# Windowed attention on one core: the output matrix on quarters of the PE array with one place for its waits, the values on the two column halves

## The diff under test

In `values`, each pair of windows was one stationary operand of 128 columns (two windows padded to 64 tokens), multiplied into all 128 partitions of `v_ps`. Now each window is a stationary operand of its own, of 64 columns, and its product goes to partitions 0 to 63 or 64 to 127. In `output`, each of the four products (two halves `h` of the rows, two halves `c` of the columns of the result) had a stationary operand of 64 x 128. Now it is two products with 64 x 64. The wait for `y_added` counts both residual halves of the octet before, and stands with the wait for `o_copied` ahead of the first matmul, followed by a `nop`.

```diff
@@ values
                 for b in range(PAIRS):
                     slot = w + 4 * (b % HALF) + 2 * (b // HALF)
-                    pair = [part[j][:, slot:slot + 2, :].rearrange("p w t -> p (w t)") for part in (xh, xl)]
-                    last = split_products([v_ps[:, b * MID:(b + 1) * MID]], [pair], [(w_hi[2][:, :], w_lo[2][:, :])])
+
+                    pair = [[part[j][:, slot + a, :] for part in (xh, xl)] for a in range(2)]
+                    last = split_products([v_ps[PAD * a:PAD * (a + 1), b * MID:(b + 1) * MID] for a in range(2)],
+                                          pair, [(w_hi[2][:, :], w_lo[2][:, :])] * 2)
                 last.then_inc(v_done, 1)
@@ output
                 pe.wait_ge(o_copied, RING * g + n + 1)
+                if n > 0:
+                    pe.wait_ge(y_added, 2 * (RING * g + n))
+                pe.nop(nofuse=True)
                 half = QCOL // 2
                 for c in range(2):
-                    for h in range(2):
-                        if c == 0 and n > 0:
-                            pe.wait_ge(y_added, 2 * (RING * g + n - 1) + h + 1)
-                        rows = slice(PAD * h, PAD * (h + 1))
-                        last = nc.tensor.matmul(y_ps[h][:, c * half:(c + 1) * half], woT[rows, :],
-                                                ot[n % 2][rows, c * half:(c + 1) * half], start=True, stop=True)
-                        if c == 1:
-                            last.then_inc(y_done, 1)
+                    for m in range(2):
+
+                        for h in range(2):
+                            rows, outs = slice(PAD * h, PAD * (h + 1)), slice(MID * m, MID * (m + 1))
+                            last = nc.tensor.matmul(y_ps[h][outs, c * half:(c + 1) * half], woT[rows, outs],
+                                                    ot[n % 2][rows, c * half:(c + 1) * half], start=True, stop=True)
+                            if c == 1 and m == 1:
+                                last.then_inc(y_done, 1)
```

## The computation

```python
Q, K, V = (_conv1x1(xp, w) for w in (wq, wk, wv))            # wq, wk, wv: 64 x 128
Qw, Kw, Vw = (to_win(Q), to_win(K), to_win(V))               # [windows, 49, 64]
attn = softmax(einsum('nqc,nkc->nqk', Qw, Kw) * mid ** -0.5)
ow = einsum('nqk,nkc->nqc', attn, Vw)                        # back to [B, 64, H, W]
y = _conv1x1(ow, wo)                                         # wo: 128 x 64
inv = bn_gamma / sqrt(bn_var + eps)
x = x + y * inv + (bn_beta - bn_mean * inv)
```

## Where the time went without the edit

| | us |
|---|---|
| median of 3 runs | 2424.06 (2421.43 to 2429.48) |
| the profiled execution, its own time | 2426.58 |
| its span in the trace | 2424.8 |
| granted TensorE clock, mean | 0.991 |
| PE busy | 2290.8 (94%) |
| PEld (weight load) busy | 1733.9 (72%) |
| DVE busy | 1974.4 (81%) |
| ACT busy | 1948.9 (80%) |
| POOL busy | 1660.7 (68%) |
| DMA, mean | 252 GB/s |

### Its profile

The page is one execution under the profiler, slowest core; times in us unless marked ns, Lnnn a source line. Parts: engine busy times, 40 slices in busy tenths (PEclk is TensorE's granted clock), DMA queues, the critical chain, the costliest instruction groups (busy, mean ns, idle before and its releaser), DMA issues.

```text
span 2424.8 us, 139444 instructions
## 1 busy us (share of the span) xinstructions
PE 2290.8 (94%) x57351; PEld 1733.9 (72%) x57351; DVE 1974.4 (81%) x4342; ACT 1948.9 (80%) x3077; POOL 1660.7 (68%) x1546
## 2 busy tenths in 40 slices
PE   0499999999999999999999999999999999999998
PEld 0277777777777777777777777777777777777776
DVE  8878888888888888888887888888888888866666
ACT  0388878888788887888888888888878888888886
POOL 1377767677677776777766777667767677677775
PEclk9999999999999999999999999999999999999999
DMA  9667766677667776777766777667767777455552
GB/s 340 248 240 270 272 258 260 255 269 271 248 261 274 278 277 240 267 268 274 271 255 256 278 271 272 253 260 271 272 257 267 266 278 272 168 183 186 185 185 107
DMA packets 110779, 611.25 MB, mean 252 GB/s; under 512 B 13088, under 2 KB 13408, under 8 KB 110688
## 3 DMA queue, kind: packets, MB, share of 16 engines
q1 hardware_dynamic: 110688, 610.42, 67.3%
HBM read 404.85 MB, written 205.52 MB: 252 GB/s over the span
## 4 chain that ended last, share of the span: by engine, by line
PE 91%; issue 4%; DVE 2%; ACT 1%; POOL 1%; DMA 0%; ACTq 0%; DVEq 0%; SPq 0%; POOLq 0%
PE qk_ps L679 23%; PE y_ps L760 18%; PE v_ps L679 16%; PE pt_ps L687 12%; PE qk_ps L747 11%; PE sc_ps L729 10%; DVE moments L376 1%; ACT qk L597 0%; DVE stats L474 0%; POOL xl L279 0%; ACT pt L608 0%; DMA xs<-x_dram 0%; POOL xh L285 0%; ACT xn L588 0%; ACT ot L624 0%
## 5 line engine op out<-in xcount | busy, mean ns | idle before, releaser
L292 POOL TENSOR_TENSOR pnorm<-prob,rinv 128x392 f32<-128x392 f32 x512 | 432.2, 844 | 674.2 <-DVE rinv L416 674.2
L279 POOL TENSOR_TENSOR xl<-xn,xh 128x784 f16<-128x784 f32 x512 | 834.6, 1630 | 0.6
L427 DVE SCALAR_TENSOR_TENSOR os<-y_ps,bias,xs 128x392 f32<-128x392 f32 x1024 | 628.5, 614 | 19.3 <-PE y_ps L760 12.9
L365 DVE BATCH_NORM_STATS2 stats<-st 128x392 f32 (+1 forms) x992 | 543.5, 557 | 4.4 <-DMA st<-x_dram 4.3
L397 DVE TENSOR_REDUCE smax<-sc_ps 128x8 f32<-128x392 f32 x512 | 289.2, 565 | 314.8 <-PE sc_ps L729 301.1
L588 ACT ACTIVATE xn<-xs,gn 128x784 f32<-128x784 f32 x428 | 467.1, 1092 | 63.2 <-issue 63.2
L285 POOL CAST xh<-xn 128x784 f16<-128x784 f32 x512 | 438.4, 856 | 78.9 <-ACT xn L588 78.9
L624 ACT ACTIVATE ot<-qk_ps 128x392 f32<-128x392 f32 x512 | 270.7, 529 | 270.0 <-PE qk_ps L747 270.0
L760 PE MATMUL y_ps<-ot,woT 64*128 64x196 f32 x4096 | 483.5, 355 | 0.9 <-DVE os L427 0.9
L597 ACT ACTIVATE qk<-qk_ps 128x784 f32<-128x784 f32 x512 | 421.6, 823 | 77.1 <-PE qk_ps L679 24.3
L679 PEld LDWEIGHTS v_ps<-w_hi,xh 128*128 128x128 f16 x4096 | 358.0, 98 | 166.3 <-issue 166.3
(11 more groups left out here) (78 smaller groups left out, 3182.9 us busy)
## 6 DMA issues: line engine op xcount, KB each, us to landing
xs<-x_dram SPq DMA_DIRECT2D x256, 784.0 KB, 5.3
out_dram<-os SPq DMA_DIRECT2D x256, 784.0 KB, 3.7
st<-x_dram SPq DMA_DIRECT2D x248, 784.0 KB, 6.7
id_sb<-ident_dram SPq DMA_DIRECT2D x1, 64.0 KB, 4.2
wo_sb<-wo_dram SPq DMA_DIRECT2D x2, 32.0 KB, 3.6
wq_sb<-wq_dram SPq DMA_DIRECT2D x1, 32.0 KB, 5.5
wk_sb<-wk_dram SPq DMA_DIRECT2D x1, 32.0 KB, 5.1
wv_sb<-wv_dram SPq DMA_DIRECT2D x1, 32.0 KB, 4.7
```

Of the source, the lines that this page charges most:

```text
L279: nc.gpsimd.tensor_tensor(slots(xl[j], w), windows(xn[j], w), slots(xh[j], w), ALU.subtract).then_inc(xl_ready, 1)
L292: nc.gpsimd.tensor_tensor(pnorm[n % 2][:, :, 0:TOK], prob[n % 2][:, :, :], rinv[n % 2][:, :].unsqueeze(2).to_broadcast([P, PAIRS, TOK]), A ...
L365: ins = nc.vector.bn_stats(stats[:, strip, c, :], st[slot][:, c * QCOL:(c + 1) * QCOL])
L427: nc.vector.scalar_tensor_tensor(po, y_ps[h][:, 0:QCOL].rearrange("p (i c) -> p i c", i=WIN), bias[:, :], px, ALU.add, ALU.add).then_inc(y ...
```

## Forecast, written ahead of the run

The prediction took TensorE as the bound: two joins save 0.19 us a round, the values' slower pace adds 0.09, so -0.10 us times 512 = -51 us, giving 2373 us, range 2310 to 2450.

## On the chip

Faster: a run takes 3.4% less time than it did.

| | before | after |
|---|---|---|
| median | 2424.31 us (4 runs, 2421.43 to 2429.48) | 2342.21 us (4 runs, 2340.88 to 2344.21) |
| ratio | | 0.966, 95% interval 0.9642 to 0.9678 |
| span of the profiled execution | 2424.8 us | 2340.3 us |
| granted TensorE clock, mean | 0.991 | 0.989 |

The change takes away 82 us, 3.4%. The page after: busy time and instructions, the chain's shares by engine, then the groups of the output, the values and their weight loads.

The account below looks back on a forecast made before the run.

Parts of the forecast that it names:

- The join of projection and values: First values matmul starts 0.26 us after the last projection pair, pairs every 0.17; equal column halves save 0.09 us a round.
- the head of the argument: Kernel bound by TensorE (matmuls 94% of span, 91% of the chain), so changes in its own order are nearly all on the path.
- The join of attend and output: Output's first pair takes 0.27 us, the next two 0.165 each; quarters in both stages save 0.10 us a round.
- the prediction's case for slower: Values cost attend's 19 ns each (+0.21 us), only the 0.09 us ahead of them is saved: 2485 us; chance of slower 0.23.
- The values' pace: In values, 48 instructions at 16.5 ns take 0.79 us instead of 0.70: 0.09 us more a round.
- The merged waits: Output's stricter single wait costs nothing: the residual ends 1.1 us ahead of the output's start.
- The two terms of the values: 0.09 us a round saved at the join ahead of values, 0.09 us added by their 48 instructions.

## Review

### Why the prediction was right in direction and range, and wrong on where the gain came from

**The main cause.** TensorE works in rounds, one for each of 512 octets of windows, and its stages cut the 128 x 128 array differently: row halves are two pieces of 64 x 128, quarters four of 64 x 64. Going from quarters to row halves stops the stream of work, and the change takes away that stop, between attend (on quarters) and the output (on row halves before). Before, the output's first weight load started 0.146 us after the last attend product had started, and its second pair of matmuls 0.27 us after its first. With the output on quarters too, its loads start while attend's products are still being started. From attend's last start to the end of the output it was 0.148 + 0.865 us in the median round and is 0.009 + 0.818: 0.186 us less of the round's 0.189, and 0.186 x 512 = 95 us. The output's change by itself ran in 2344.24 us against 2425.43 (ratio 0.9663), the full change in 2342.21 (ratio 0.966). That the switch is what costs, and not the size of the operands, is shown by a kernel with one half of the output on row halves and the other on quarters: 2511.73 us against 2424.21, slower than with no quarters at all. Which property of the cut counts, the rows, the columns, or that a new piece overlaps several old ones, no run separates. The Trainium skill, page "TensorEngine Tiling (Array Packing)", section "Key Properties", says that changing the tiling mode, and not just the tile, drains the engine. These runs agree as far as they show it: there is a stop at both switches, 0.15 us ahead of the first load behind attend and 0.23 us of idle weight loading at the second switch inside the output.

**The join of projection and values: right in size, wrong in worth.** The prediction took 0.09 us off each round for it; the projection's stage fell by 0.098 us. But the time didn't move: with only the values' change the kernel took 2426.27 us against 2425.43 (ratio 0.9998). The step that failed stands at the head of the argument: that what changes in TensorE's own order is nearly all on the path, because the matmuls are busy for 94% of the span. Attend writes where the projection has written (`qk_ps`), so it waits for ScalarE's copy of the projection. From the last projection product: 0.372 us until the copy starts, 0.823 us of copy, 0.256 us until attend, 1.451 us together. Before the change that distance was 1.471 us. So of all that values and scores might save, 0.020 us a round could count. Not even that was left: with the wait in front of it, attend's products start over 0.464 us instead of 0.447, and from the last projection product to attend's last it was 1.917 us before and is 1.916 after. One copy after the change:

```profile
1205.63 0.82 ACT L597 ACTIVATE qk<-qk_ps 128x784 f32<-128x784 f32 x1
```

The copy ends at 1206.45 and attend starts at 1206.71. The prediction has no copy in it, and the profile before gave little reason to look for one: attend's group there has 21.4 us of waiting for it, in 16 waits.

```profile
L747 PE MATMUL qk_ps<-pt,vt 49*64 49x49 f32 x16384 | 345.3, 221 | 23.6 <-ACT qk L597 21.4 <-ACT pt L608 1.5 <-issue 0.6
```

A wait of 0.03 us a round doesn't show there: after the change, when most rounds have it, the group has 28.0 us. With the copy cut to 0.50 us by leaving half of its columns out, the same change of the values gained 17.5 us (2414.20 to 2396.75).

**The join of attend and output: too small.** The prediction took 0.10 us a round, read from the output's slow first pair. Measured: 0.139 us between attend's last start and the output's first, and 0.047 in the output's stage, 0.186 us. The first is what the prediction left out: the stop ahead of the first load lay hidden in the 0.61 us read as attend's own work. The second is what came of its 0.10: the first products are 0.09 us faster (the next ones start 0.18 us behind them and not 0.27), but the last four start over 0.049 us where the last two took 0.007. With the output's change alone both stages together fell by 0.186 us as well (1.460 to 1.274). The same reading gave attend a pace of 19 ns, and so the prediction's case for slower: with the stop taken off, attend's 32 products start over 0.447 us before the change, 14.4 ns each. The scores' 14.4 ns had a wait in them too: their products start over 0.379 us, 12.2 ns each.

**The values' pace: cost overstated.** Predicted 16.5 ns for each of 48 instructions, 0.09 us more a round. Measured: 0.727 us over 47 steps, 15.5 ns, where 24 instructions had spanned 0.681 us, so 0.046 us more. A pair of half-width products starts together (3 to 4 ns apart) and needs 31 ns, where one full-width product had needed 29.6. The weight load of 64 columns takes 113 ns where that of 128 took 98; before the change:

```profile
L679 PEld LDWEIGHTS v_ps<-w_hi,xh 128*128 128x128 f16 x4096 | 358.0, 98 | 166.3 <-issue 166.3
```

By the Trainium skill, page "TensorE: Matmul & The Clock Gate", section "Weight-path perf modes — Fast Weight Load (FWL) and DoubleRow", the fast load of weights needs all 128 columns. The trace agrees in direction (113 against 98 ns), but most of the slower load is hidden, as the pace shows.

**The merged waits cost nothing: right.** With the waits alone in one place the kernel took 2424.04 us against 2424.21 (ratio 0.9997). They gave nothing either.

**The sum.** Predicted -0.10 us a round and 2373 us; measured -0.189 us in the median round and 2342 us. The term that was on the path had been put too low, 0.10 for 0.186. The two terms of the values cancelled each other on paper (0.09 saved, 0.09 added), so that the copy, which the prediction lacked, didn't show in its sum: that was luck. 0.189 x 512 = 97 us, and the time fell by 82. In the traces, rounds over 0.5 us longer than the median (25 before, 29 after; the longest, of 7 to 9 us, come once an image) hold 54 us of excess before and 70 us after, which is about the difference. In the longest of them before, at 346.9 us, the scores start 1.8 us behind the last values product; the granted clock is 1.00 from 346 to 351 us and 0.58 in the mean from 351 to 357, so part of it ran at the lower of the two levels (1.2 and 2.4 GHz), and the output took 1.61 us instead of 0.87. Why the rounds after the change lose more was not tested.

### What to carry to other kernels

When small matmuls of several stages follow each other, count the changes of cut (full array, halves, quarters) in a round and put like beside like: the one taken away here was worth 0.19 us a round, though the new cut needs twice the instructions, and the one between projection and values had cost 0.10 us (0.264 against 0.166 us from the last start to the next). Before adding up what a busy engine saves, measure for each stretch of its round the chain through the other engines that runs beside it; a stretch that is within 0.02 us of such a chain has 0.02 us to give at most, however busy the engine is. A stop at a join hides in the stage ahead of it, so take a stage's pace from its own first and last starts and not from the start of the next stage.

### What the runs showed of the hardware that was not expected

- The stop between attend and the output is always the same: 0.148 us (median, last start to next first start) for 64 x 128 behind quarters, in all six kernels that have this join, whether the waits stood in one place or two. A small new operand doesn't avoid it: 64 x 64 behind 64 x 128, in the output with both cuts, had weight loading idle for 0.23 us.
- Loads of the next stage run ahead freely across a join of equal cut, though the operands, the PSUM tensors and the number of rows in use (49 and 64) differ: 0.009 us between the last start of attend and the first of the output, 0.020 with the output's change alone.
- A float32 output product on quarters keeps the pace of the larger one: behind the first group, every 0.166 us four instructions of 64 x 64 start, where two of 64 x 128 did.
- Attend's 32 products start over 0.464 us where attend starts 0.256 us behind the copy that it waits for (the values' change), over 0.447 where it starts 0.275 us behind it (before), and over 0.429 where 0.599 (before with the short copy); all are medians. So a late copy costs attend up to 0.035 us on top of the waiting.
